# The low part of one product pair moved to GpSimd, one more pair split, and the gathers interleaved with it

**Profile.** How to read it: one execution, slowest core, us unless ns; L and a number is a source line. 1 busy time by engine, 2 the same in 40 slices (tenths; PEclk the granted TensorE clock), 3 DMA queues, 4 the chain that set the end, 5 groups by cost and what they waited for, 6 DMA issues and landing times.

```text
span 2166.7 us, 26687 instructions
## 1 busy us (share of the span) xinstructions
PE 2110.6 (97%) x6216; PEld 1175.8 (54%) x6216; DVE 2008.2 (93%) x972; ACT 1807.4 (83%) x5073; POOL 603.1 (28%) x324
## 2 busy tenths in 40 slices
PE   1899999999999999999999999999999999999999
PEld 1455555555555555555555555555555555555554
DVE  3899999999999999999999999999999999999981
ACT  3688888888898898888888888888888888888883
POOL 3223323323323313323313313313323323321000
PEclk9899999999999999999999999999999999999999
DMA  8786786786786686787687687687687677677630
GB/s 182 152 181 147 147 180 147 148 181 147 147 178 148 149 178 148 148 176 150 148 173 153 148 171 155 149 169 157 147 168 159 148 165 161 148 162 163 139 77 1
DMA packets 116750, 330.12 MB, mean 152 GB/s; under 512 B 21633, under 2 KB 38177, under 8 KB 116610
## 3 DMA queue, kind: packets, MB, share of 16 engines
q1 hardware_dynamic: 107778, 319.99, 69.7%
q0 software_dynamic: 8192, 8.40, 2.3%
q10 hardware_dynamic: 768, 1.59, 0.3%
HBM read 313.12 MB, written 16.78 MB: 152 GB/s over the span
## 4 chain that ended last, share of the span: by engine, by line
PE 97%; DMA 2%; SPq 1%; DVE 0%; issue 0%; POOL 0%; ACT 0%; POOLq 0%
PE acc L426 95%; PE acc_top L487 1%; DMA x_twice<-gath 1%; PE acc L487 1%; DMA shifts<-x_twice 1%; SPq L289 0%; DMA base_sb<-in_table_base 0%; DVE low L353 0%; SPq L283 0%; POOL gath L241 0%; DMA gath<-in_tables,rows_sb 0%; SPq L264 0%; DVE prod L345 0%; ACT high L507 0%; SPq L297 0%
## 5 line engine op out<-in xcount | busy, mean ns | idle before, releaser
L426 PE MATMUL acc<-prod,w_sb 128*128 128x512 f32 x3328 | 1461.7, 593 | 29.7 <-DVE prod L345 29.7
L345 DVE TENSOR_TENSOR prod<-h,shifts 128x2048 f32<-128x2048 f32 x512 | 1149.6, 2286 | 65.2 <-ACT h L531 63.2
L426 PEld LDWEIGHTS acc<-prod,w_sb 128*128 128x128 f32 x3328 | 631.9, 190 | 750.8 <-issue 735.4
L531 ACT ACTIVATE h<-acc,b_sb 32x1024 f32<-32x1024 f32 x508 | 562.5, 1107 | 127.6 <-PE acc L426 122.0
L540 ACT ACTIVATE acc<-acc,b_sb 128x64 f32<-128x64 f32 (+1 forms) x2048 | 580.0, 288 | 44.1 <-PE acc L426 42.5
L507 ACT ACTIVATE high<-prod 128x2048 fp32r<-128x2048 f32 (+1 forms) x256 | 430.4, 1718 | 138.0 <-PE acc L426 133.7
L241 POOL DMA_INDIRECT gath<-in_tables,rows_sb x256 | 494.1, 1930 | 109.1 <-issue 59.6
L353 DVE TENSOR_TENSOR low<-prod,high 128x2048 fp32r<-128x2048 f32 (+1 forms) x256 | 511.9, 2020 | 7.8 <-ACT high L507 4.4
L236 POOL TENSOR_TENSOR rows_sb<-ids_sb,base_sb 128x4 int32<-128x4 int32 x64 | 108.8, 1700 | 1246.2 <-DMA x_twice<-gath 1240.6
L540 ACT ACTIVATION_READ_ACCUMULATOR acc<-acc,b_sb (+2 forms) x2048 | 438.9, 214 | 1.5
L426 PE MATMUL acc<-high,w_high 128*128 128x512 f32 x896 | 330.9, 450 | 23.2 <-DVE low L353 23.2
(11 more groups left out here) (24 smaller groups left out, 90.1 us busy)
## 6 DMA issues: line engine op xcount, KB each, us to landing
shifts<-x_twice SPq DMA_DIRECT2D x508, 512.0 KB, 9.2
x<-x_twice SPq DMA_DIRECT2D x256, 128.0 KB, 2.8
x_twice<-gath SPq DMA_DIRECT2D x256, 64.0 KB, 11.1
gath<-in_tables,rows_sb POOLq DMA_INDIRECT x256, 5.5
w_sb<-in_w ACTq DMA_DIRECT2D x1, 1024.0 KB, 7.7
shifts<-x_twice SPq DMA_DIRECT2D x4, 256.0 KB, 5.6
shifts<-x_twice SPq DMA_DIRECT2D x8, 128.0 KB, 7.3
wt_sb<-in_wt SPq DMA_DIRECT2D x1, 512.0 KB, 12.7
```

Source lines behind the costliest of these rows:

```text
L345: dve.tensor_tensor(prod[slot][:, :, :], a, b, ALU.mult).then_inc(unit_made, 1)
L426: last = pe.matmul(acc[:, cols], w, x[:, cols], start=start, stop=stop)
L531: last = act.activation(h4[p][g * FIELDS:(g + 1) * FIELDS, half, :], acc0[lo:lo + FIELDS, :], ACT.Relu, bias=b0_sb[lo:lo + FIELDS, 0:1])
```

**Timings so far.**

| | before |
|---|---|
| median of 3 runs | 2167.27 us (2167.07 to 2168.28) |
| span of the profiled execution | 2166.7 us |
| TensorE busy, matmul | 2110.6 us (97%) |
| VectorE busy | 2008.2 us (93%) |
| ScalarE busy | 1807.4 us (83%) |
| GpSimd busy | 603.1 us (28%) |
| chain that ended last | PE 97%, DMA 2% |
| one split tile, pairs of fp32r matmuls in mid-run | start at 1014.62, 1015.08, 1015.53 us (six matmuls a tile) |
| VectorE low part, 128x1024 | 1219 ns |
| SyncE's issues of one chunk | store 1.86 us, x 1.75 us, shifts 2.12 us |

**Computes.**

```python
e = stack([tbl_f[ids[:, f]] for f in range(32)], axis=1)       # 1024 x 32 x 64
# one layer, with h = e at first, x0 = e:
z   = einsum('bhd,bmd->bhmd', h, x0).reshape(batch, H * 32, 64)
out = relu(einsum('bcd,oc->bod', z, W) + b)                    # 128 outputs
# layer 0: out[:, :64] goes on as h, out[:, 64:] is kept; layer 1 keeps all
z = sum over the 64 columns of what is kept                    # 1024 x 192
h = relu(concat([z, dense_ctx]) @ W_top1 + b_top1)
h = relu(h @ W_top2 + b_top2)
y = h @ W_top3
```

**Patch.**

- Pair (l1, 3) is split as well: nine tiles, not seven. ScalarE makes its high part after that of (l1, 2), VectorE its low part, after the product of (l1, 4).
- The low part of (l1, 2) is made on GpSimd, in two subtractions of 128x1024, and counted by a semaphore of its own.
- GpSimd's program is now: gather chunks 0 and 1, then in each step c gather chunk c+2 and make the low part of chunk c.
- The first weight matrix of the tower takes the memory of `w0_mi_sb`, no longer needed by then.

```diff
-SPLIT = {("l1", 0): 1, ("l1", 1): 2, ("l0", 1): 2, ("l1", 2): 2}
+SPLIT = {("l1", 0): 1, ("l1", 1): 2, ("l0", 1): 2, ("l1", 2): 2, ("l1", 3): 2}
+POOL_LOW = ("l1", 2)
...
-        wt1_0 = sb("wt1_0", [FEATS0 + DENSE, T1])
+        wt1_0 = w0_mi_sb[0:FEATS0 + DENSE, :, :].rearrange("p t o -> p (t o)")
...
+        dve_lows = [x for x in split if x[1] != POOL_LOW]
+        pool_lows = [x for x in split if x[1] == POOL_LOW]
...
-            steps(pool, gather, gather)
+            def low_part(c, unit):
+                r, last = place(split_pairs, PARTS, c, unit)
+                if last:
+                    pool.wait_ge(unit_used, count(order, c, last[1], last[0]))
+                pool.wait_ge(high_made, count(split, c, unit))
+                slot, _ = place(pairs, RING, c, unit)
+                pool.tensor_tensor(low[r][:, 0, :], prod[slot][:, 0, :], high[r][:, 0, :].bitcast(f32), ALU.subtract)
+                pool.tensor_tensor(low[r][:, 1, :], prod[slot][:, 1, :], high[r][:, 1, :].bitcast(f32), ALU.subtract)\
+                    .then_inc(pool_low_made, 1)
+
+            gather((0, 0))
+            gather((0, 1))
+
+            def step(c):
+                if not isinstance(c[0], int) or number(c) + 2 < CHUNKS:
+                    gather((c[0] + 1, c[1]))
+                low_part(c, POOL_LOW)
+
+            steps(pool, step, step)
...
@@ VectorE, product(): the wait for a free ring slot
-                if last and SPLIT.get(last[1]) == PAIR:
-                    dve.wait_ge(low_made, count(split, c, last[1], last[0]))
+                if last and last[1] == POOL_LOW:
+                    dve.wait_ge(pool_low_made, count(pool_lows, c, last[1], last[0]))
+                elif last and SPLIT.get(last[1]) == PAIR:
+                    dve.wait_ge(low_made, count(dve_lows, c, last[1], last[0]))
...
@@ VectorE, step(); tail() likewise
                 product(c, ("l1", 3))
-                low_part(c, ("l1", 2))
-                for u in range(4, SHIFTS):
+                product(c, ("l1", 4))
+                low_part(c, ("l1", 3))
+                for u in range(5, SHIFTS):
                     product(c, ("l1", u))
...
@@ TensorE, use()
-                if n:
-                    pe.wait_ge(low_made, count(split, c, unit))
+                if unit == POOL_LOW:
+                    pe.wait_ge(pool_low_made, count(pool_lows, c, unit))
+                    r, _ = place(split_pairs, PARTS, c, unit)
+                elif n:
+                    pe.wait_ge(low_made, count(dve_lows, c, unit))
...
@@ ScalarE, step(); tail() likewise
                 high_part(c, ("l1", 2))
+                high_part(c, ("l1", 3))
```

More of the change, by code:

```diff
@@ L133, in dlrm_tower @@
         low_made = sem("low_made")
+        pool_low_made = sem("pool_low_made")
         unit_used = sem("unit_used")
@@ L452, in layer0 @@
                 use(c, ("l0", 0), acc0, start=True)
-                pe.wait_ge(low_made, count(split, c, "squares"))
+                pe.wait_ge(low_made, count(dve_lows, c, "squares"))
                 banks(acc0, w0_sq_parts[:, :], squares_parts[:, :]).then_inc(unit_used, 1)
```

**Estimate beforehand.** TensorE bounds the kernel before, at 32.4 us a pass; after, a ring of 29.4, 14.2 and 5 us, 48.6 us long, does. With 64 passes and 94 us outside them: about 3200 us, range 2950 to 3450.

**Outcome.** Change in run time: +55.1%.

The kernel takes 3361.37 us with the change (median of 4 runs, 3357.1 to 3370.38) against 2167.17 us before: a ratio of 1.5514, 95% interval 1.5491 to 1.5536, so 1194 us more.

What follows compares the result with a forecast made beforehand.

Steps and rivals of the forecast that it cites:

- a ring that the new order of gathers closes: Through GpSimd's gather, SyncE's store and loads, VectorE's layer-0 product and GpSimd's subtractions: claimed 48.6 us a pass, against 32.4.
- some 16 us a chunk: Claimed growth of VectorE's and TensorE's waits, more than the saving of 0.7 us a chunk can touch.
- From the end of the low part to the next layer-0 product: Gather 9.3 us, its landing 5.5, store and x issues 1.9 each, shifts 1.6, their landing 9.2: together 29.4 us.
- From that product to the end of the high part of (l1, 2): VectorE's first layer-0 product to the end of that high part, read from the timeline before the change: 14.2 us.
- so I take 5 us for both, waits included: GpSimd's two subtractions, estimated from VectorE's 1.22 us for that shape and GpSimd's small addition of 1.44 us.
- If nothing else moves: Condition for the extra split's saving on TensorE: 0.7 us a chunk, 46 us in all.
- The other side: Gather and loads overlap the pass, the ring stays shorter than TensorE's pass, 2121 us result; chance of faster 0.03.

**Why the prediction was right.**

The forecast was 3200 us (2950 to 3450), slower by half because of a ring that the new order of gathers closes: a chain of waits that leads from the low part in one pass, through the gather, the store and the loads, to the low part in the next, and whose length is the time of a pass. Measured were 3361 us.

**The main cause was the one named.** GpSimd works in order (its next gather starts at 1529.70, just as the low part is done at 1529.73), so the gather of chunk k+2 now waits until the low part of chunk k-1 is made, and SyncE holds the load of k+1 back behind the store of k+2. The changed kernel with the gathers moved one chunk further ahead, and all else kept, took 2494.7 us: 867 of the 1194 us lost go away with the ring. The kernel before with only the new order of gathers, each behind a wait for the high part of (l1, 2), no arithmetic moved and no further tile split, took 2890.5 us (one run): the order alone makes a kernel that was bound by TensorE one that waits for loads. In the changed kernel VectorE waits 932.5 us for the shifted copies, once a chunk; before it waited 24.7 us. The forecast that VectorE and TensorE would each wait some 16 us a chunk held too: in the pass read VectorE idles 13.8 us for the copies and 1.3 us for h, and TensorE 12.5 and 4.1 us.

**The ring's terms.** The sum was 48.6 us. From the end of the low part to the next layer-0 product the sum was 29.4 us; the pass read shows 1529.73 to 1558.79, 29.1 us. That it fits is in part luck, as two errors cancel: the gather lands sooner (3.3 us in the median, not 5.5), and the shifted copies later (11.8 us, not 9.2). From that product to the end of the high part of (l1, 2) the sum was 14.2 us; the pass shows 13.7 us.

**The term that was mis-sized** is "so I take 5 us for both, waits included", the two subtractions on GpSimd. They take 8.6 us in the pass read (4.24 and 4.39), and with that the ring is 29.1 + 13.7 + 8.6 = 51.4 us, where the pass is 51.46. Over the first 62 passes they take 8.0 us on average, as the first of them is not held up in every pass. The mean pass is 51.7 us, so all the rest of the ring is 43.7 us, and the sum had 29.4 + 14.2 = 43.6: the two subtractions are nearly all of the 3.1 us by which the sum was short. In 61 passes that makes 189 us; the last two passes, with no gather left to stand behind, are 38.8 and 35.3 us long and give 23 us back, which leaves 166 us, close to the 161 us by which the forecast was short.

**Why a subtraction takes 4.4 us.** GpSimd and VectorE take turns. On the last chunk of the changed kernel VectorE has nothing to do when the subtractions start, and there each takes 2.3 us; VectorE's low part, issued at 3301.15 in the middle of the second, ends only at 3305.31, 2.16 us after it:

```profile
3298.50 2.36 POOL L235 TENSOR_TENSOR low<-prod,high 128x1024 fp32r<-128x1024 f32 x1 [27.11 <-ACT high L515]
3300.81 2.34 POOL L236 TENSOR_TENSOR low<-prod,high 128x1024 fp32r<-128x1024 f32 x1
3301.15 4.16 DVE L356 TENSOR_TENSOR low<-prod,high 128x2048 fp32r<-128x2048 f32 x1 [3.63 <-ACT high L515]
```

In mid-run VectorE is at work, and each instruction stands behind one of the other engine. In 21 of the first 62 passes the first subtraction starts just ahead of VectorE's product and still takes 2.4 us, and then the two products take 8.82 us, where two take 4.49 undisturbed:

```profile
1624.11 2.41 POOL L235 TENSOR_TENSOR low<-prod,high 128x1024 fp32r<-128x1024 f32 x1 [32.10 <-ACT high L515]
1626.48 4.39 POOL L236 TENSOR_TENSOR low<-prod,high 128x1024 fp32r<-128x1024 f32 x1
1624.21 8.82 DVE L348 TENSOR_TENSOR prod<-h,shifts 128x2048 f32<-128x2048 f32 x2
```

In the changed kernel with gathers three chunks ahead GpSimd comes second: both subtractions take 8.3 us, the two products beside them 6.69 us, and the low part behind them 3.86 us after an idle of 0.49 us, where it takes 2.29. In either case VectorE is through 4.3 us later, about 2.2 us for each subtraction, and a subtraction of 4.39 us is 2.1 us behind VectorE's instruction and 2.3 us of its own. The kernel before had a sign of it: GpSimd's addition of four columns took 1.44 us and ended at 1009.71, when VectorE's product had just ended (1009.65).

The Trainium skill says, in SBUF — State Buffer, section "SBUF: two separate sides", that the port pair that the two engines share is "an exclusive lock, not a bandwidth split", and that the loser waits for the whole instruction, also where VectorE's instruction has two SBUF inputs and GpSimd's reads SBUF. The traces agree: whichever came second got through only after the other's instruction of 2.2 to 2.3 us had ended. The Trainium skill's GPSIMD Engine Reference, section 3.1, gives 4497 ns for a two-input float32 instruction on 2048 columns, so as an estimate 2.25 us for 1024; that agrees with the 2.34 and 2.36 us measured with VectorE idle.

**"If nothing else moves": what the split could bring.** The 46 us saved on TensorE were set aside as out of reach, and they were, also without the ring. The extra split alone, with its low part on VectorE, took 2342.4 us, 175 more than before: VectorE, 93% busy before, became the limit at 35.2 us a pass, 33.4 us of work and 1.8 us of waiting for h. GpSimd's low part alone, without the extra split and without the ring, took 2552.9 us. There a second, shorter ring holds, read from the trace and not tried with a third buffer: with two buffers for the parts, the high part of (l1, 2) waits until TensorE has used (l1, 1), and from then 1.9 us of ScalarE and 8.3 us of GpSimd lie ahead of TensorE's work on (l1, 2), and it has only 6.6 us of other work for that time, so that it idles 3.8 us a pass, 247 us in all. Another 140 us are longer matmuls: in the pass read TensorE was granted half its clock for some 3 us after the wait. The two are the 386 us that this kernel is slower than the one before. The prediction did not see this ring. My forecast for that run, 2310 to 2430 us, allowed for a wait of up to 4.1 us on TensorE, but had nothing for the clock behind it.

**The other side**, that the gather and loads overlap the pass and 2121 us come out, asked for a ring under 31.7 us. The gather and the loads alone take 29 us and do not overlap with the 14 us from the layer-0 product to the high part.

**TensorE's clock** was not in the forecast and matters little for the main result. The mean granted clock fell from 0.994 to 0.835. The windows of one pass of the changed kernel show both levels (columns: busy us of each engine, granted clock, DMA):

```profile
1510.00:1515.00 5.00, 4.19 (x8) 2.82 (x9) 5.00 (x3) 2.12 (x13) 0.00 (x0) 0.50 1.04 206
1515.00:1525.00 10.00, 10.00 (x35) 6.43 (x34) 9.94 (x6) 3.83 (x2) 3.86 (x1) 0.98 0.09 16
1529.00:1534.00 5.00, 4.22 (x10) 3.35 (x11) 5.00 (x2) 4.95 (x15) 4.23 (x3) 0.50 0.00 0
```

TensorE idled 12.47 us before 1510.81 and 4.11 us before 1529.78, and after each it was granted half its clock (1.2 of 2.4 GHz): matmul pairs start 0.85 us apart, then 0.46. In the long ring it decides almost nothing: TensorE was done with (l1, 1) at 1519.03, and the product that the high part also needs was ready at 1518.73, so at most 0.3 us a pass. In the short ring TensorE's stretch is inside, and there the slow matmuls count: TensorE was busy for 140 us longer with the same matmuls as before.

**What to carry to other kernels.**

Before work with a wait is put into an in-order engine that also prefetches, write down which compute result each prefetch now stands behind, and walk from there through every queue back to that compute: if the walk closes, its length and not the busiest engine is the time of a pass. One more chunk of distance gave 867 us back here. A share of 28% busy does not make an engine free: GpSimd's instructions of 2.3 us cost 2.1 to 2.2 us of waiting on each side when VectorE, 93% busy before, runs two-input instructions beside them, and their latency goes into every ring of buffers that they become part of.

**What was not expected of the hardware.**

- GpSimd's indirect DMA instructions seem to be paced by VectorE too; this is read from timelines, and no run was made for it. While VectorE works without a gap they take 1.88 to 1.90 us and start 2.19 to 2.20 us apart, the spacing of VectorE's instructions (2.20 us); one that started in a gap of VectorE (1538.49 to 1539.77 in the changed kernel, start at 1539.61) took 0.94 us. In the kernel with the new order of gathers alone the shortest took 943 ns and the median 1897 ns.
- A store that had taken 11.1 us to land took 1.6 us in the changed kernel, where SyncE issues it with no other load under way, although it is the same 64 KB (medians of the two pages). No run looked for the cause.
- After an idle of only 3.8 us TensorE was granted the lower clock for some of its matmuls, and not at once: in the kernel with GpSimd's low part alone it started again at 1502.22, the granted clock was 0.93 from 1502.30 to 1503.30 and 0.50 from 1503.40 to 1506.60, with pairs 0.85 us apart.
